# A graph network's edge loop: the leaky rectifier split over ACT and DVE, masks over six steps, PE's order and warm-up

### What does this kernel compute?

```python
def mlp2(v, W1, b1, W2, b2):
    return leaky_relu(v @ W1 + b1, 0.1) @ W2 + b2

x_t = mlp2(x, W1n, b1n, W2n, b2n)              # 3125 x 64 -> 128 -> 64
e_t = mlp2(edge_attr, W1e, b1e, W2e, b2e)      # 103125 x 32 -> 64 -> 64
agg = segment_sum(x_t[src] * e_t * dp_scale, dst)
x1 = layernorm(x + layernorm(x + agg * res_w) * gamma + beta)
h_N = segment_sum(x1[src], dst) / max(degree, 1)
out = layernorm(x1 + concat(x1, h_N) @ W.T + b)
```

### Which lines change?

The rectifier was two terms, `relu((1-s)(z+b))` and `s(z+b)`, both written by ACT, and PE multiplied both with `W2e` and added them up in PSUM. Now ACT writes `s(z+b)`, DVE takes the larger of that and `z+b`, and PE multiplies once. In a step of PE `hidden(g+2)` now stands ahead of `edge_rows(g+1)`. The 25 masks of a drawn group were made in five steps of five; now they are made in six steps, of five and five times four, in up to three places of a step. Drawn groups are 15, 25, ... instead of 14, 24, ... The warm-up products before the node MLP are eight instead of four, with four more after its first two chunks.

```diff
-WARM = 4
+WARM = 8
+KEEP = 4
-    DRAWN = list(range(14, 187, 10))
+    DRAWN = list(range(15, 187, 10))
-    MASKS_EACH = 5
+    LEAD = 11
+    MASK_PLAN = [(2, 2, 1)] + [(2, 1, 1)] * 5
...
-        hT = lb("hT", [P, SLOTS, 2, 2, P])
+        hT = lb("hT", [P, SLOTS, 2, P])
...
+    # ACT
-            def leaky(g, s):
+            def sloped(g, s):
                 act.wait_ge(h_done, g + 1)
                 wait_from(act, et_done, g - 1)
-                nc.scalar.activation(hT[:, s, 0, :, :], z, ACT.Relu, bias=b1e_up[:, 0:1], scale=1.0 - SLOPE)
-                nc.scalar.activation(hT[:, s, 1, :, :], z, ACT.Identity, bias=b1e_lo[:, 0:1],
-                                     scale=SLOPE).then_inc(leaky_done, 1)
+                nc.scalar.activation(hT[:, s, :, :], hidden_of(s), ACT.Identity, bias=b1e_lo[:, 0:1], scale=SLOPE).then_inc(sloped_done, 1)
...
+    # PE
+            warm(WARM)
...
             node_hidden(0)
             node_hidden(1)
+            warm(KEEP)
             pe.wait_ge(second_loaded, 16)
...
     edge_rows:
                 pe.wait_ge(leaky_done, g + 1)
                 for a in range(2):
-                    for part in range(2):
-                        mm = nc.tensor.matmul(ps_e[sl][:, a * P:(a + 1) * P], hT[:, sl, part, a, :], w2e_bd[:, :],
-                                              start=False, stop=(a == 1 and part == 1))
+                    mm = nc.tensor.matmul(ps_e[sl][:, a * P:(a + 1) * P], hT[:, sl, a, :], w2e_bd[:, :], start=False, stop=(a == 1))
...
     step:
+                    if exists(g + 2):
+                        hidden(g + 2, (j + 2) % RING, turn + (j + 2) // RING)
                     if exists(g + 1):
                         edge_rows(g + 1, nx, True)
-                    if exists(g + 2):
-                        hidden(g + 2, (j + 2) % RING, turn + (j + 2) // RING)
...
+    # DVE
+            def leaky(g, s):
+                dve.wait_ge(sloped_done, g + 1)
+                h = hT[:, s, :, :]
+                nc.vector.scalar_tensor_tensor(out=h, in0=hidden_of(s), scalar=b1e_sb[:, 0:1], in1=h, op0=ALU.add, op1=ALU.max).then_inc(leaky_done, 1)
+            for g in range(SLOTS):          # ahead of the keys and the flag
+                leaky(g, g)
...
+            def masks_at(g, part):
+                for m, counts in enumerate(MASK_PLAN):
+                    for n in drawn_at(g + LEAD - m):
+                        first = sum(sum(x) for x in MASK_PLAN[:m]) + sum(counts[:part])
+                        masks(n, first, first + counts[part])
...
     add_windows:
                     add_sums(g, sl, base)
+                    if isinstance(g, int):
+                        masks_at(g, 1)
                     add_counts(g, base)
+                    if isinstance(g, int):
+                        masks_at(g, 2)
...
     step:
                     messages(g, j, turn)
                     if exists(g + 1):
                         one_hots(g + 1, (j + 1) % SLOTS)
+                    if exists(g + SLOTS):
+                        leaky(g + SLOTS, j % SLOTS)
...
-                        for n in drawn_at(g + 9):
+                        for n in drawn_at(g + LEAD):
                             find_nodes(n)
-                        for m in range(MASKS_EACH):
-                            for n in drawn_at(g + 9 - m):
-                                masks(n, m * MASKS_EACH, (m + 1) * MASKS_EACH)
+                        masks_at(g, 0)
```

More of the change, by code:

```diff
@@ L81, in gnn_kernel @@
     LAST_JOB = {g: NEAR.index((g - 5 + TILES - 1, -1, g, TILES - 1, 0, 0)) for g in DRAWN}
-    MASKS_EACH = 5
+    LEAD = 11
+    MASK_PLAN = [(2, 2, 1)] + [(2, 1, 1)] * 5
+    assert sum(sum(x) for x in MASK_PLAN) == BLKS
     XB, XC, XR = 8, (AC - PARTS * D, AC - 2 * PARTS * D), AC - 2 * PARTS * D
@@ L87, in gnn_kernel @@
     FREE_BLKS = [sum(NODE[n]) for n in (2, 3)]
-    MOVED = [g - 9 > NEAR[FREE[0] - 1][0] for g in DRAWN]
-    ROOMY = [g - 10 > NEAR[FREE[1] - 1][0] for g in DRAWN]
+    MOVED = [g - LEAD > NEAR[FREE[0] - 1][0] for g in DRAWN]
+    ROOMY = [g - LEAD > NEAR[FREE[1] - 1][0] for g in DRAWN]
     FIXED_LAST = max(n for n in range(len(DRAWN)) if not MOVED[n])
@@ L113, in gnn_kernel @@
     for g in DRAWN:
-        busy |= set(range(g - 10, g + 1))
+        busy |= set(range(g - LEAD - 1, g + 1))
     UNROLLED = {g // RING for g in busy}
@@ L151, in gnn_kernel @@
         cols = sb("cols", [P, 64])
-        b1e_sb, b1e_up, b1e_lo, scl, eps_sb, zero_col, unused = (cols[:, i:i + 1] for i in range(7))
+        b1e_sb, spare, b1e_lo, scl, eps_sb, zero_col, unused = (cols[:, i:i + 1] for i in range(7))
         rw_bc = cols[:, 8:10]
@@ L213, in gnn_kernel @@
         fixed_home = (A[:, 0:TILES, XG0:AC].bitcast(F32), A[:, 0:TILES, XG0 + 2 * D:AC], A[:, 0:EARLY_BLKS, XR:XG0].bitcast(I32),
-                      A[:, 0, XR:XR + 2 * TILES].bitcast(I32), A[:, TILES:TILES + 2, XG0:AC].bitcast(I16))
+                      A[:, TILES:TILES + 2, XG0:AC].bitcast(I16))
         FB = FREE_BLKS[0]
         roomy_home = (A[:, FB:FB + TILES, 0:4 * D].bitcast(F32), A[:, FB:FB + TILES, 2 * D:4 * D],
-                      A[:, FB:FB + TILES, 4 * D:8 * D].bitcast(I32), A[:, FB, 8 * D:8 * D + 2 * TILES].bitcast(I32),
-                      A[:, FB + 1:FB + 3, 8 * D:12 * D].bitcast(I16))
+                      A[:, FB:FB + TILES, 4 * D:8 * D].bitcast(I32), A[:, FB + 1:FB + 3, 8 * D:12 * D].bitcast(I16))
         drawn_lof = cols[:, 11:11 + TILES]
+        drawn_lo = drawn_lof.bitcast(I32)
         part_col = cols[:, 15:16]
@@ L283, in gnn_kernel @@
         h_done = sem("h_done")
+        sloped_done = sem("sloped_done")
         leaky_done = sem("leaky_done")
@@ L380, in drawn_src, with node_of @@
             return home(n)[2]
-        def drawn_lo(n):
+        def node_of(n):
             return home(n)[3]
-        def node_of(n):
-            return home(n)[4]
         def drawn_at(g):
@@ L454, in row_of, with hidden_of @@
             return v.rearrange("(a d) -> a d", a=1).to_broadcast([P, n])
+        def hidden_of(s):
+            return ps_h[s].rearrange("p (a e) -> p a e", a=2)
         def natural(table):
@@ L564, in step @@
                     load_ahead(g, j, turn)
-                    for n in drawn_at(g + 10):
+                    for n in drawn_at(g + LEAD + 1):
                         wait_from(sp, node_found, n)
-                        wait_from(sp, hot_done, n)
                         if ROOMY[n]:
@@ L705, in g_load @@
                 act.dma_start(g_dst_i[:, :], dst_cols).then_inc(g_loaded[layer], 16)
-            def leaky(g, s):
+            def sloped(g, s):
                 act.wait_ge(h_done, g + 1)
                 wait_from(act, et_done, g - 1)
-                z = ps_h[s].rearrange("p (a e) -> p a e", a=2)
-                nc.scalar.activation(hT[:, s, 0, :, :], z, ACT.Relu, bias=b1e_up[:, 0:1], scale=1.0 - SLOPE)
-                nc.scalar.activation(hT[:, s, 1, :, :], z, ACT.Identity, bias=b1e_lo[:, 0:1],
-                                     scale=SLOPE).then_inc(leaky_done, 1)
+                nc.scalar.activation(hT[:, s, :, :], hidden_of(s), ACT.Identity, bias=b1e_lo[:, 0:1], scale=SLOPE).then_inc(sloped_done, 1)
             def square(count, y, to):
@@ L761, in node_stages @@
                 part_two(n)
-            act.wait_ge(bias_ready, 3)
+            act.wait_ge(bias_ready, 2)
             for g in range(SLOTS):
-                leaky(g, g)
+                sloped(g, g)
             act.wait_ge(flag_made, 1)
@@ L779, in ahead @@
                         copy_keys(g + SLOTS, j % SLOTS)
-                        leaky(g + SLOTS, j % SLOTS)
+                        sloped(g + SLOTS, j % SLOTS)
                     for c in clear_at(g):
@@ L844, in _, with warm @@
             ones = msg[:, :, :, :].rearrange("p s k c -> p (s k c)")
-            for _ in range(WARM):
-                nc.tensor.matmul(ps[:, 7, 0:2 * P], ones[:, 0:P], ones[:, 0:2 * P], start=True, stop=True)
+            def warm(count):
+                for _ in range(count):
+                    nc.tensor.matmul(ps[:, 7, 0:2 * P], ones[:, 0:P], ones[:, 0:2 * P], start=True, stop=True)
+            warm(WARM)
             def node_hidden(c):
@@ L876, in _ @@
             pe.wait_ge(zeroed, 1)
-            pe.wait_ge(bias_ready, 4)
+            pe.wait_ge(bias_ready, 3)
             def hidden(g, j, turn):
@@ L1143, in _ @@
             nc.vector.tensor_scalar(b1e_lo[:, :], b1e_sb[:, :], SLOPE, None, ALU.mult).then_inc(bias_ready, 1)
-            nc.vector.tensor_scalar(b1e_up[:, :], b1e_sb[:, :], 1.0 - SLOPE, None, ALU.mult).then_inc(bias_ready, 1)
             dve.wait_ge(idents, 2)
@@ L1222, in find_low @@
                 dve.wait_ge(idx_landed[g % RING], 16 * (g // RING) + 16)
-                nc.vector.tensor_scalar(drawn_lo(n), idx[:, g % RING, :], P - 1, None, ALU.bitwise_and).then_inc(low_found, 1)
```

(3 more changed lines are left out.)

### Where does the old version spend its time?

One profiled execution on the slowest core, in us unless ns is written; L12 is line 12 of the kernel. 1 busy time (PEld: TensorE's weight loads), 2 busy tenths in 40 slices (PEclk: granted clock), 3 DMA queues, 4 the chain that ended last, 5 costly groups with the idle time before them and its releaser, 6 DMA issues.

```text
span 1002.6 us, 26156 instructions
## 1 busy us (share of the span) xinstructions
PE 889.7 (89%) x8897; PEld 716.7 (71%) x8897; DVE 732.5 (73%) x2599; ACT 258.1 (26%) x757; POOL 728.2 (73%) x746
## 2 busy tenths in 40 slices
PE   6789797989997989979898999879999989998896
PEld 4567585768776777858676887767887868776675
DVE  5776867686875778675878687686868886866765
ACT  3221321222231313231222222222212231222214
POOL 3777777776777777777777677777777777777760
PEclk9879999979999999998999999998999999999998
DMA  7332332322232323232232243232323223222221
GB/s 172 78 78 68 75 77 70 85 63 72 62 78 67 84 67 81 68 76 68 75 84 69 73 118 81 68 79 67 74 65 82 70 76 81 59 75 67 69 53 37
DMA packets 118443, 75.43 MB, mean 75 GB/s; under 512 B 78165, under 2 KB 105941, under 8 KB 118309
## 3 DMA queue, kind: packets, MB, share of 16 engines
q0 software_dynamic: 23488, 48.15, 18.3%
q1 hardware_dynamic: 91333, 24.26, 10.6%
q10 hardware_dynamic: 3488, 1.31, 0.5%
HBM read 69.97 MB, written 2.44 MB: 72 GB/s over the span
## 4 chain that ended last, share of the span: by engine, by line
PE 59%; POOL 12%; DVE 12%; issue 10%; DMA 4%; DVEq 1%; ACT 1%; POOLq 0%; SPq 0%
PE ps L979 15%; PE ps L897 14%; POOL xg L601 12%; PE ps L912 11%; PE ps L919 6%; PE ps L885 6%; PE ps L963 4%; DVE oh_key L1242 3%; PE ps L893 3%; DVE A L1215 2%; DMA xg<-xt_table,idx 2%; DVE msg L1198 1%; ACT fin_sq L730 1%; PE ps L861 1%; DMA w1n_sb<-W1n_two 1%
## 5 line engine op out<-in xcount | busy, mean ns | idle before, releaser
L601 POOL DMA_INDIRECT xg<-xt_table,idx x734 | 722.1, 984 | 243.6 <-issue 208.7
L712 ACT ACTIVATE hT<-ps,cols 128x256 f32<-128x256 f32 x202 | 95.6, 473 | 636.0 <-PE ps L885 631.9
L1242 DVE TENSOR_SCALAR oh_key<-iota_k,keyf 128x500 bf16<-128x500 f16 x808 | 245.5, 365 | 1.2 <-ACT keyf L696 1.2
L897 PE MATMUL ps<-w2e_bd,hT 128*128 128x128 f32 x1616 | 243.9, 296 | 0.0
L897 PEld LDWEIGHTS ps<-w2e_bd,hT 128*128 128x128 f32 x1616 | 204.3, 199 | 26.0 <-issue 2.0
L912 PE MATMUL ps<-oh_key,xg 128*128 128x500 bf16 x736 | 190.7, 382 | 1.0 <-DVE A L1257 1.0
L1257 DVE TENSOR_TENSOR A<-ps,A 128x500 f32 x202 | 136.2, 674 | 69.3 <-PE ps L912 67.1
L979 PE MATMUL ps<-A 128*128 128x192 bf16 x1800 | 169.1, 254 | 8.3 <-DVE A L1215 8.2
L979 PEld LDWEIGHTS ps<-A 128*128 128x128 bf16 x1800 | 155.8, 101 | 26.1 <-DVE A L1215 15.0
L919 PEld LDWEIGHTS ps<-oh_rel,msg 128*65 128x65 f32 x1616 | 126.6, 145 | 20.7 <-DVE msg L1198 20.5
L919 PE MATMUL ps<-oh_rel,msg 128*65 128x20 f32 x1616 | 126.3, 214 | 16.9 <-DVE msg L1198 16.8
(11 more groups left out here) (109 smaller groups left out, 411.8 us busy)
## 6 DMA issues: line engine op xcount, KB each, us to landing
ea<-ea_t SPq DMA_DIRECT2D x202, 64.0 KB
xg<-xt_table,idx POOLq DMA_INDIRECT x734
A<-src_rows SPq DMA_DIRECT2D x18, 256.0 KB
idx<-src_cols SPq DMA_DIRECT2D x202, 2.0 KB
xt_table<-ident_h ACTq DMA_DIRECT2D x1, 800.0 KB, 11.0
xt_table<-xt_sb SPq DMA_DIRECT2D x6, 128.0 KB, 2.0
A<-A SPq DMA_DIRECT2D x2, 384.0 KB
out<-acc SPq DMA_DIRECT2D x5, 128.0 KB
```

The source lines that it names most:

```text
L601: nc.gpsimd.indirect_dma_start(out=rows[:, j, k, :], out_offset=None, in_=table[:, :], in_offset=bass.IndirectOffsetOnAxis(ap=index[:, j, ...
L712: nc.scalar.activation(hT[:, s, 0, :, :], z, ACT.Relu, bias=b1e_up[:, 0:1], scale=1.0 - SLOPE)
L897: mm = nc.tensor.matmul(ps_e[sl][:, a * P:(a + 1) * P], hT[:, sl, part, a, :], w2e_bd[:, :], start=False, stop=(a == 1 and part == 1))
L1242: nc.vector.tensor_scalar(oh_key[:, sl, k, :], iota_k[:, 0:KEYS], kf[:, KEY, k:k + 1], None, ALU.is_equal)
```

### How fast was the old version?

| | |
|---|---|
| median of 3 runs (lowest to highest) | 1012.96 us (1007.5 to 1013.18) |
| the profiled execution's own time | 1004.45 us |
| its span in the trace | 1002.6 us |
| mean granted TensorE clock, share of full | 0.956 |
| PE busy | 889.7 us (89%) |
| DVE busy | 732.5 us (73%) |
| GpSimd (POOL) busy | 728.2 us (73%) |
| ACT busy | 258.1 us (26%) |

### What did the forecast say?

The prediction took GpSimd's chain of gathers (931 us) as the bound, with PE nearly even. From the profiled 1004.45 us it took 15 us of waits, giving 989, and added 2 us for remaining spread: 991 us, range 978 to 1006.

### What happened to the run time?

Run time went up by 0.63%.

| | before | after |
|---|---|---|
| median of 20 runs | 1007.18 us | 1014.97 us |
| lowest to highest | 1003.66 to 1021.18 | 1008.13 to 1022.20 |
| profiled execution, its span | 1002.6 us | 1012.9 us |
| mean granted TensorE clock in it | 0.956 | 0.926 |

The ratio is 1.0063, 95% interval 1.0037 to 1.0088: slower by 0.6%, where 991 us was forecast.

The account below looks back on a forecast made before the run.

Parts of the forecast that it names:

- GpSimd's gathers, not PE, set the end: Edge loop: 734 back-to-back gathers with their issue make a 931 us chain; PE, busy 889.7 us, is nearly even.
- the 122 forecast: Second edge product on PE: halving it takes about 122 of its 243.9 us, 0.6 us per step.
- Nothing of this touches the gathers.: GpSimd's row gathers, 984 ns each, stay unchanged, so PE's 122 us saving lies almost wholly beside them.
- 15 of GpSimd's 20 us of waits for PE and DVE would go: GpSimd's waits for slots, 15.5 + 4.5 us on PE and DVE: about 15 us would leave the end.
- DVE's added pass, 202 x 0.42 = 85 us beside the path: One 128x256 pass from PSUM per step, priced like the 417 ns message product: DVE rises from 732.5 to about 817 us.
- the 989.45 us of the sum: Profiled 1004.45 us less 15 us of waits, written as 989, before 2 us for what stays of the spread.
- The way to slower, DVE as the bound in mask steps (1030 us): Where masks are made, DVE runs 0.2 to 0.3 us over the gathers in 108 steps, ending at 1030 us; slower 0.09.
- The 4.9 us of the forecast: DVE's work in a mask step, from message to reduction: about 4.9 us plus idle time, against 5.1 us of gathers.
- Warm-up at plus or minus 1 us: Longer warm-up, its second place and two early rectifier passes ahead of the flag: together plus or minus 1 us.

### Why was the prediction wrong?

The prediction was 991 us (978 to 1006), faster, with 0.77 for faster by over 1%. The measured time is 1014.97 us against 1007.18, ratio 1.0063 [1.0037, 1.0088].

- **That GpSimd's gathers, not PE, set the end.** Right. PE's product of the hidden values with `W2e` fell from 243.9 to 153.2 us and the span didn't follow. (That is 90.7 us, not the 122 forecast: the products that stayed took 315 ns for 296, at a mean granted clock of 0.926 for 0.956.) From the first gather to the last, GpSimd has hardly a gap beyond its 0.30 us.
- **"Nothing of this touches the gathers."** This is the step that failed. No instruction of a gather was changed, but the gathers' sum went from 722.1 to 736.0 us, more than the whole growth of the span (10.3 us). DVE's one-hot and mask instructions (TENSOR_SCALAR on 16-bit data in SBUF) hold a gather up. Moving half of the rectifier to DVE (732.5 to 805.6 us busy) made gathers meet them oftener: 97 gathers of 1.09 us or more instead of 31, and 92 of the 97 in the 108 steps in which DVE makes masks. The step failed in the other direction as well: with the pass left out, the rest of the change brought the gathers down to 712.9 us.
- **That 15 of GpSimd's 20 us of waits for PE and DVE would go.** Mis-sized. Those 20 us were 53 waits, and 0.30 us of each is the gap in front of any gather. Real waits came to 5.6 us before, and the gaps fell by 4.8 us.
- **DVE's added pass, 202 x 0.42 = 85 us beside the path.** It measured 474 ns and 95.8 us, a small miss. The large one is its price, put at nothing: of the 25.3 us between the 989.45 us of the sum and the profiled 1014.72 us, 13.9 us are longer gathers, 10.2 us are waits that weren't there to be saved, and 1.4 us is the later start. With the pass left out of the changed kernel (so without the rectifier's maximum), it took 991.74 us, ratio to before 0.9816 [0.9736, 0.9896]. With a pass of 473 ns that nobody waits for added to the kernel before, it took 1045.51 us, ratio 1.0322 [1.0255, 1.0388].
- **The way to slower, DVE as the bound in mask steps (1030 us).** The side, the engine and the steps were right, the mechanism wasn't. GpSimd didn't stand waiting for DVE, as its gaps fell; the time was lost inside the gathers. Nor was DVE the bound: it was busy for 4.1 us in such a step, 91% of it. The 4.9 us of the forecast don't add up from the terms named, which come to about 4.4 us.
- **Warm-up at plus or minus 1 us.** Too narrow. In the profiled runs the first gather came 1.4 us later. With the short warm-up in the changed kernel one execution had it at 27.8 instead of 22.9 us, at a granted clock of 0.65 over the first 30 us against 0.84.

The main cause of the outcome is DVE's added pass. It costs about 2.5% in the changed kernel (1.0063 against 0.9816 without it), and eats the 1.8% that the rest of the change gives. The gathers took 736.0 us with it and 712.9 us without, 23.1 us less. That it costs through the one-hots and masks was shown by replacing them in the changed kernel by TENSOR_REDUCE instructions in the same places, so that the matrices hold wrong numbers: although DVE rose to 860.0 us, the gathers fell to 701.3 us, 955 ns each, and the kernel took 995.19 us, ratio 0.9825 [0.9753, 0.9897].

The traces show where the pass costs: in the steps in which DVE makes masks, and nowhere else. A step is counted here from its first one-hot to that of the next, and a mask step is one in which a mask begins; "spread" is the new plan of six steps.

| kernel | masks | added pass | a gather in mask steps | in other steps |
|---|---|---|---|---|
| before | five in a row | no | 1023 ns | 950 ns |
| before, with a pass added | five in a row | yes | 1120 ns | 949 ns |
| changed, masks as before | five in a row | yes | 1087 ns | 953 ns |
| changed, pass left out | spread | no | 988 ns | 948 ns |
| changed | spread | yes | 1053 ns | 948 ns |

The pass adds 65 to 97 ns to each gather of a mask step, and spreading the masks takes about 34 ns off.

The Trainium skill, page "SBUF — State Buffer", section "Who interferes with whom", says that a DVE instruction in a two-port mode and GpSimd's descriptor work exclude each other from a shared pair of SBUF ports. The traces agree in that long gathers end about 120 ns behind a one-hot or mask instruction; the mode itself no trace here shows.

Of the smaller parts, putting the masks back to five steps of five gave 1.0141 [1.0072, 1.0211], so spreading them helps, likely by 0.8%. Putting PE's order back gave 1.0101 [1.005, 1.0153] and the short warm-up 1.0063 [1.0015, 1.011]; neither can be told from the changed kernel's 1.0063. Why one more instruction makes gathers meet masks oftener stays open. How full DVE is doesn't explain it alone: in mask steps it was busy for 91% at 1053 ns a gather in the changed kernel, and for 84% at 1120 ns in the kernel before with the pass added. How far the pass shifts the two engines' work in time, and so which instruction a gather meets, was not tested by itself.

### What carries over to other kernels?

Where GpSimd issues indirect DMAs back to back, an instruction added to DVE is not free, even with DVE idle for a fifth of the time: price it by how much longer the gathers get, and price the kinds of step apart. Here it cost 65 to 97 ns a gather in the steps with masks and nothing in the others. Read the mean of the gathers beside their median, since a mean that stands above it is waiting that no view of waits lists, and take the standard gap off each listed wait before calling it recoverable. What this kernel wants is fewer mask instructions on DVE, or shorter runs of them, rather than less PE work. A pass kept out of the mask steps was not tried.

### What did the runs show of the hardware?

- A wait inside a gather: the median is 944 ns; held up, it ends about 120 ns behind DVE's TENSOR_SCALAR, or runs its last 820 ns behind a mask. One of 1.85 us ran across a mask, the messages and four one-hots.
- It works both ways: a mask takes 279 ns in the median and 468 ns at the 95th percentile of the kernel after, and each of the 70 masks of 400 ns or more ends 111 to 121 ns behind the end of a gather.
- A TENSOR_REDUCE of 473 ns, 202 times, lengthened the gathers by 30.5 us in all, and only in the steps with masks (1023 to 1120 ns; 950 to 949 ns in the others). The same kind of instruction left the gathers at 955 ns when it stood in for the one-hots and masks.
- With four warm-up products the node MLP ran at the high clock in the profiled run of the kernel before (16 products in 1.93 us), and at the low one in that of the changed kernel with the short warm-up (3.60 us).
